# Three of four mixes as diagonal products on TensorE, and another order of prefixes and slots

### What does this kernel compute?

```
x = x + fp8(layernorm(x)) @ fp8(ctx) + mask          # 4 batches of 256 x 256
t = layernorm(x).reshape(1024, 256)
scores = softmax(t @ gate_w.T)                       # 16 experts
weights, indices = top_k(scores, 2)
for e in range(16):
    w_e = sum(where(indices == e, weights, 0), -1)
    y += swiglu(t, w1[e], w3[e], w2[e]) * w_e[:, None]   # inner width 176
z = swiglu(t, sw1, sw3, sw2)                         # shared expert, inner width 352
return x + (y + z).reshape(x.shape)
```

### Which lines change?

Batches 1 to 3 are no longer mixed by VectorE. ScalarE writes twelve 128 x 128 diagonal matrices of the softmax weights (into space of the expert weights, by then used up), PE multiplies them with the rows of `y_buf` and sums in PSUM, and VectorE adds the sum to x: one add for batch 1, one for batch 2, two for batch 3, whose sum starts on top of its shared result. Batch 0 is mixed as before. In the front, prefixes, slots, two low splits and one shared product change places on PE and VectorE, and in the expert loop the low split of step 14 goes and step 5 gets a second one.

```diff
-LO_AT = {-1: 1, **{s: 2 - s % 2 for s in range(RAW)}, **{s: 1 for s in range(RAW, E - 1)}}
+LO_AT = {-1: 1, **{s: 2 - s % 2 for s in range(RAW)}, RAW - 3: 2, **{s: 1 for s in range(RAW, E - 2)}}
...
+        w_diag = hi_raw[:, 0:(NT - 2) * TOPK * P].rearrange("p (i k m) -> p i k m", i=NT - 2, k=TOPK)
...
+        rows_ps = {1: bank[0], 2: bank[1]}
+        last_ps = [bank[4], bank[6]]
...
+            def row_diag(b):                                   # ScalarE
+                for i in (2 * b, 2 * b + 1):
+                    for k in range(TOPK):
+                        last = a.activation(w_diag[:, i - 2, k, :], ident[:, :], ACT.Copy, scale=weight[:, i, k:k + 1])
+                last.then_inc(diag_made, 1)
...
-            for n in range(LAST_BATCH, SHK * B):
-                shared_silu(n)
+            shared_silu(LAST_BATCH)
+            shared_silu(LAST_BATCH + 1)
+            act.wait_ge(weights_made, 1)
+            row_diag(1)
+            shared_silu(LAST_BATCH + 2)
+            row_diag(2)
+            row_diag(3)
...
+            def add_rows(b):                                   # VectorE
+                dve.wait_ge(rows_mixed, b)
+                dve.wait_ge(z_added, b + 1)
+                xb = x1[:, 2 * b:2 * b + 2, :].rearrange("p h d -> p (h d)")
+                v.tensor_tensor(xb, xb, rows_ps[b][:, :], ALU.add).then_inc(mixed, 2)
+
+            def add_last(h):
+                dve.wait_ge(rows_mixed, B - 1 + h)
+                xi = x1[:, NT - 2 + h, :]
+                v.tensor_tensor(xi, xi, last_ps[h][:, h * D:(h + 1) * D], ALU.add).then_inc(mixed, 1)
...
             choose(0)
             round_x(2)
+            round_ctx(3)
             slots(0)
-            round_ctx(3)
+            shared_mul(0)
             attend(2)
             attended_moments(2)
-            shared_mul(0)
+            choose(1)
             round_x(3)
-            choose(1)
             shared_mul(1)
+            slots(1)
             attend(3)
             attended_moments(3)
             shared_mul(2)
-            slots(1)
             choose(2)
             slots(2)
             shared_mul(3)
-            down_lo(0)
+            down_lo(0, 1)
             add_z(0)
             choose(3)
-            down_lo(1)
+            down_lo(2)
             slots(3)
-            down_lo(2, 3, 4)
+            down_lo(3, 4)
...
             mix(0)
-            mix(1)
-            mix(2)
-            add_z(B - 1)
-            mix(B - 1)
+            add_rows(1)
+            add_rows(2)
+            add_last(0)
+            add_last(1)
...
+            def mix_rows(b, h, to, first):                     # TensorE
+                for k in range(TOPK):
+                    last = mm(to[:, h * D:(h + 1) * D], w_diag[:, 2 * b + h - 2, k, :], y_buf[:, b, h, k, :],
+                              start=(first and k == 0), stop=(k == TOPK - 1))
+                return last
...
             shared_up(2)
+            prefix(1)
             attention(3)
             turn_t(4)
             turn_t(5)
-            prefix(1)
             gate_logits(4)
             gate_logits(5)
             shared_up(3)
+            prefix(2)
             shared_down(0)
             turn_t(6)
             turn_t(7)
-            prefix(2)
             gate_logits(6)
             gate_logits(7)
+            shared_up(4)
             prefix(3)
-            shared_up(4)
             shared_up(5)
...
             shared_down(B - 1)
+            for b in range(1, B - 1):
+                pe.wait_ge(diag_made, b)
+                pe.wait_ge(y_loaded[b], 16)
+                mix_rows(b, 0, rows_ps[b], True)
+                mix_rows(b, 1, rows_ps[b], True).then_inc(rows_mixed, 1)
+            pe.wait_ge(diag_made, B - 1)
+            pe.wait_ge(y_loaded[B - 1], 16)
+            for h in range(2):
+                mix_rows(B - 1, h, last_ps[h], False).then_inc(rows_mixed, 1)
```

More of the change, by code:

```diff
@@ L195, in build @@
         mixed, out_stored = sem("mixed"), sem("out_stored")
+        weights_made, diag_made, rows_mixed = sem("weights_made"), sem("diag_made"), sem("rows_mixed")
         dve_link, pool_link = sem("dve_link"), sem("pool_link")
@@ L679, in soft_weights @@
                 link(v.reciprocal(total, total))
-                link(v.tensor_tensor(weight, soft[:, :, E:E + TOPK], total.unsqueeze(2).broadcast_to([P, NT, TOPK]), ALU.mult))
+                v.tensor_tensor(weight, soft[:, :, E:E + TOPK], total.unsqueeze(2).broadcast_to([P, NT, TOPK]), ALU.mult) \
+                    .then_inc(weights_made, 1)
+            def add_rows(b):
[7 more added lines that the diff above has]
+                v.tensor_tensor(xi, xi, last_ps[h][:, h * D:(h + 1) * D], ALU.add).then_inc(mixed, 1)
             def mix(b):
                 tiles = (2 * b, 2 * b + 1)
+                dve.wait_ge(weights_made, 1)
                 dve.wait_ge(y_loaded[b], 16)
@@ L884, in shared_down @@
                         m, w0 = SHC[k], DC * SUP + k * D
-                        last = mm(z_ps[:, h * D:(h + 1) * D], h_plain[0:m, sh_slot(SHK * b + k), h * P:(h + 1) * P],
-                                  sw[0:m, w0:w0 + D], start=(k == 0), stop=(k == SHK - 1))
+                        last = mm((z_ps if b < B - 1 else last_ps[h])[:, h * D:(h + 1) * D], h_plain[0:m, sh_slot(SHK * b + k), h * P:(h + 1) * P],
+                                  sw[0:m, w0:w0 + D], start=(k == 0), stop=(k == SHK - 1 and b < B - 1))
                 last.then_inc(sd_done, 1)
```

### What did one profiled run look like?

One profiled execution on the slowest core, in us unless ns is written; L12 is line 12 of the kernel. 1 busy time (PEld: TensorE's weight loads), 2 busy tenths in 40 slices (PEclk: granted clock), 3 DMA queues, 4 the chain that ended last, 5 costly groups with the idle time before them and its releaser, 6 DMA issues.

```text
span 154.8 us, 2762 instructions
## 1 busy us (share of the span) xinstructions
PE 119.8 (77%) x737; PEld 101.0 (65%) x737; DVE 111.9 (72%) x319; ACT 95.0 (61%) x261; POOL 86.1 (56%) x119
## 2 busy tenths in 40 slices
PE   0266024996995899889999999988999999887710
PEld 0124012874884678666687899978999999875500
DVE  1977899869956949967898899994656555413694
ACT  3343972961758769787875667774667776665000
POOL 6799604208367776287757778885455555561000
PEclk9999999999998579999999999999999999999996
DMA  5899999999999992452134347443433210002963
GB/s 176 271 386 387 319 331 320 254 404 397 403 395 397 403 349 84 132 62 56 48 91 128 103 135 168 137 114 105 121 91 76 79 48 5 0 0 67 373 244 132
DMA packets 21359, 30.14 MB, mean 195 GB/s; under 512 B 7288, under 2 KB 15676, under 8 KB 21216
## 3 DMA queue, kind: packets, MB, share of 16 engines
q1 hardware_dynamic: 17328, 24.68, 47.3%
q0 software_dynamic: 4016, 5.29, 12.5%
HBM read 20.43 MB, written 13.33 MB: 218 GB/s over the span
## 4 chain that ended last, share of the span: by engine, by line
PE 52%; DVE 23%; issue 7%; POOL 6%; DMA 5%; ACT 4%; DVEq 0%; POOLq 0%; SPq 0%; ACTq 0%
PE bank L1001 14%; PE bank L872 8%; PE bank L990 4%; PE bank L1014 4%; PE bank L979 4%; DVE x L689 4%; PE bank L885 4%; DVE r L560 2%; DMA lo_raw<-y_pairs 2%; PE bank L1032 2%; PE bank L1028 2%; PE bank L1031 2%; PE bank L1029 2%; PE bank L1030 2%; PE bank L857 2%
## 5 line engine op out<-in xcount | busy, mean ns | idle before, releaser
L326 POOL DMA_INDIRECT y_pairs<-mx,ints x31 | 35.0, 1128 | 21.7 <-ACT mx L503 12.5
L872 PE MATMUL bank<-r,sw 128*128 128x256 f32 (+1 forms) x96 | 26.8, 433 | 2.7 <-DVE h_plain L604 2.7
L1001 PE MATMUL bank<-w_hi,xT 128*128 (+1 forms) x92 | 24.0, 342 | 1.1 <-DVE w_lo L590 1.1
L872 PEld LDWEIGHTS bank<-r,sw 128*128 128x128 f32 (+1 forms) x96 | 19.3, 209 | 7.7 <-DVE h_plain L604 3.9
L308 POOL DMA_INDIRECT x_slots<-r x16 | 16.3, 1020 | 9.7 <-issue 5.0
L488 ACT ACTIVATE q_ctx<-bank 128x176 f32<-128x176 f32 x31 | 9.8, 317 | 15.3 <-PE bank L1001 12.4
L320 POOL DMA_INDIRECT x_slots<-r,ints x14 | 14.7, 1047 | 7.0 <-issue 3.7
L779 DVE TENSOR_TENSOR q_ctx<-q_ctx,bank 128x176 f32<-128x176 f32 x31 | 10.4, 337 | 10.4 <-ACT q_ctx L488 9.7
L392 ACT ACTIVATE r<-x,small 128x256 f32<-128x256 f32 x16 | 8.7, 593 | 14.3 <-POOL small L300 14.3
L1001 PEld LDWEIGHTS bank<-w_hi,xT 128*128 128x128 f32 x92 | 14.9, 189 | 1.5 <-issue 1.3
L1001 PE MATMUL bank<-w_lo,xT 128*128 (+1 forms) x46 | 14.8, 322 | 0.0
(11 more groups left out here) (139 smaller groups left out, 306.6 us busy)
## 6 DMA issues: line engine op xcount, KB each, us to landing
lo_raw<-weights_dram SPq DMA_DIRECT2D x16, 480.0 KB, 11.9
x_slots<-lo_raw SPq DMA_DIRECT2D x1, 4144.0 KB, 23.3
xg<-x_slots SPq DMA_DIRECT2D x31, 128.0 KB
hi_raw<-weights_dram SPq DMA_DIRECT2D x16, 128.0 KB, 12.1
lo_raw<-y_pairs SPq DMA_DIRECT2D x4, 512.0 KB, 5.0
sw<-shared_dram SPq DMA_DIRECT2D x1, 1088.0 KB, 8.7
x<-x_dram SPq DMA_DIRECT2D x4, 256.0 KB, 2.9
r<-context_dram SPq DMA_DIRECT2D x2, 512.0 KB, 6.6
```

What stands on the lines that cost most here:

```text
L326: pool.indirect_dma_start(y_dram, bass.IndirectOffsetOnAxis(ap=dest_of[:, j:j + 1], axis=0), yo[:, j % YSLOT, :], None, bounds_check=TOPK ...
L872: last = mm(up_ps[n % 2][0:m, part * S:(part + 1) * S], sw[:, w0:w0 + m], xT_all[:, b, c, :], start=(c == 0), stop=(c == DC - 1))
L1001: last = mm(to, half[:, n % 2, c * P:(c + 1) * P], wt[:, bass.ds(e * row + c * UP, UP)], start=(q == 0), stop=(q == 3 * DC - 1))
```

### How fast was the old version?

| | us |
|---|---|
| measured, median of 3 | 157.32 |
| the profiled execution | 156.51 |
| its span | 154.8 |
| PE busy | 119.8 (77%) |
| VectorE (DVE) busy | 111.9 (72%) |
| ScalarE (ACT) busy | 95.0 (61%) |
| GpSimd (POOL) busy | 86.1 (56%) |

### Did it help?

The edit cost 1.4% of the run time.

The kernel became slower: 159.81 us (median of 4 runs, 158.39 to 160.93) for 157.31 (median of 4), ratio 1.0137, 95% interval 1.0106 to 1.0167. The forecast was 154.0 us. The profiled execution took 160.01 us for 156.51 before, its span is 157.2 us for 154.8.

The account below looks back on a forecast made before the run. The tail was taken as bound by a chain of shared products on PE, vector adds and the store; gains of 1.6 (tail), 0.9 (loop) and 0.8 (front) sum to 3.3 us, giving 154.0 us, between 152.7 and 155.3.

Parts of the forecast that it names:

- three gains: Tail, expert loop and front were to gain 1.6, 0.9 and 0.8 us, 3.3 us in sum.
- the low split: Expert loop: moving the last weight split to an earlier step closes a PE hole of 1.1 us, counted as 0.9.
- the mixes: Tail: twelve VectorE steps become 12 PE products, ending about 150.85 us for 152.52, 1.7 us earlier, 1.6 in the sum.
- the third, the front: Front: a shared product fills PE's 2.58 us idle, VectorE's work before the spill slots moves up; about 0.8 us gained.
- GpSimd places rows at 1.28 us apiece until 61.3, whatever comes earlier: Front: GpSimd's placements end at 61.3 us regardless; with some 2 us to land, they limit the gain to about 0.8.
- the hoped gain: Front: about 0.8 us, from VectorE's gate at 63.43, placements until 61.3 and some 2 us for the last to land.
- the strongest way to slower: Tail: short gaps cost PE its speed, 24 products from 144.73 take twice 236 ns each; 159.6 us, slower given 0.06.
- 12 products of the same shape: Tail: PE's mixes, in order behind the last shared product ending at 147.56, take 0.236 us each, until 150.4.
- PE as the tail's limit: Tail: PE instead of VectorE sets the end, at 150.4 us plus one last add of 0.45, about 150.85.
- ScalarE's diagonals as free: Tail: writing the diagonals falls into ScalarE's waits for PE and should cost nothing.
- The 0.2 us set aside for bunched stores: Tail: bunched stores may take back 0.2 us of the 1.7 us gain.
- The hole behind it: Expert loop: PE's groups at 101.78 and 104.89, behind a 0.90 split, leave a 1.1 us hole that should close.

### Why was the prediction wrong?

It forecast 154.0 us, 3.3 us faster, from three gains; the measured time is 159.81, 2.5 us slower. One gain came (the low split), one turned into a loss (the mixes), and the third, the front, became the main loss.

**Main cause: one move in the front.** VectorE makes the slot numbers of batch 1 ahead of the attention and moments of batch 3 instead of behind them. With that one move put back and all else of the change kept, the kernel took 156.72 us, ratio 0.9959 to the kernel before where the change has 1.0137. The new front alone, in the kernel before, made it 159.78 us.

How it costs: GpSimd works out scale and shift of batch 3's normalisation ahead of a row of thirteen placements, and for that it waits for VectorE's moments. The row starts at 46.50 us for 44.58 and its last placement issues at 62.56 for 60.35. Not all of it is the change's: the first load of x took 2.81 us for 2.43 before any changed instruction ran, and in two kernels that kept the old front the row started at 45.14 and 45.19 us. The one move is 1.10 us of the rest; with it put back the row starts at 45.78 and its last placement issues at 61.46. The rows land 2.4 us after the last issue, VectorE's gate on them runs at 65.07 for 63.43, and the shared expert's last up product, behind the gate, begins at 66.29 for 64.64. By then PE has idled 2.18 us for 0.54, its granted clock falls to 0.50, which is 1.2 GHz, and eight records take 3.41 us for 1.97. So in the two traces the front is late by 3.09 us: 1.64 from the gate and 1.44 from the clock. With the one move put back the gate runs at 63.93, PE idles 1.50 us, the clock stays at 1.00, and the first expert product comes at 70.96 us, as with the old front (70.45 to 71.27 in three kernels). So 1.10 us of delay at the last placement cost 2.58 us: the gate waits for that placement, and the clock fell on top of it.

**The step that failed there** was "GpSimd places rows at 1.28 us apiece until 61.3, whatever comes earlier". The rate is about right (1.34 us on average over the row after the change, 1.31 before), but the start of the row was taken as given. It hangs on VectorE's moments of batch 3 through the normalisation on the same GpSimd queue, and the change puts 0.83 us of other work ahead of them. An earlier slot number of batch 1 is worth nothing, since its placements stand behind that normalisation in the queue. The size of the hoped gain was too large as well: the rows land 2.4 us after the last issue, and the gate stood 0.64 us behind that landing (62.79 by the first load of slots, 63.43 for the gate), so no more than 0.64 was to be had instead of 0.8. The forecast's own figures don't give 0.8 either: 61.3 and 2 us for the landing are 63.3, which is 0.1 ahead of the gate.

**The clock.** The forecast saw PE's clock as the strongest way to slower, but in the tail, where the granted clock stayed at 1.00; that its 159.6 us for that case lies near the measured time is luck. The clock fell in the front. Nine products that nobody reads, put into PE's idle gap there, kept it at 1.00; the eight records took 1.97 us again and the kernel 157.51 us, ratio 1.0029 for 1.0137, though the placements were as late as ever. By median spans that is 155.75 us for 157.15, and the 1.4 us agree with the 1.44 us of the eight records. So the clock is more than half of the time lost inside the span (at most 1.85 us, over the 155.3 of the kernel before), and it is a consequence of the late gate. The Trainium skill, in "TensorE: Matmul & The Clock Gate", section "The HAM clock gate", lists two states of the clock, idle at 1.2 GHz and busy at 2.4 GHz. The trace agrees with the two levels: 1.00 over 64 to 66 us, 0.50 over 68 to 70 us behind the idle gap. The change also mended an idle stretch of PE: at the old place of the last prefix PE had idled 2.58 us, with a granted clock of 0.61 over 50 to 58 us where it is now 1.00. Nothing came of it, since the gate on the placements lies behind it.

**The mixes: the sign was wrong, by a count.** The step was "12 products of the same shape" at 236 ns each behind the shared product, which got 1.7 us out of the tail. There are 12 products, but each of 128x256 f32 is two records; the 12 records of the shared product that gave the 236 ns were six products. PE works 5.34 us on 24 records behind the shared product, where 2.83 was forecast. The tail from the last expert product to the last add became 15.67 us for 15.05, 0.62 longer. With the mixes alone the kernel took 157.81 us, ratio 1.0027 (1.0000 to 1.0053). PE as the tail's limit, and ScalarE's diagonals as free, were right: the last diagonals were done at 148.39, PE came to them at 149.28. The 0.2 us set aside for bunched stores no run shows: from the last add to the end the change takes 2.12 us for 2.28. The Trainium skill states in "FP8 and Floating Point Precision", section "TensorE Precision Notes", that a true FP32 product takes four passes through the array. By an estimate from that page of the Trainium skill, four passes of 256 columns at 2.4 GHz are 0.43 us, and the trace has 0.44 us for the two records of a product.

**The low split was right.** The hole behind it closed: from first to last expert product 65.87 us for 67.02, 1.15 gained with 0.9 forecast. With the mixes alone, and the split in its old place, the stretch is 67.01; with the front put back and the split moved it is 65.84. That kernel took 156.68 us, ratio 0.9974 (0.9950 to 0.9998), so split and mixes together gain a little at most.

Three things stay open. Why the clock fell behind 2.18 us of idle time and held behind 1.50 us with the one move put back, no run shows, since none varied the length of the gap alone. Nor is every execution of the change alike: one of its four had a granted clock of 1.00, a span of 156.3 us and 158.39 us, the others 0.978 and spans from 157.1. And 0.9 us of the 2.5 us lost lies outside the span: measured time less span is 2.67 us in the change (median) and 1.72 in the kernel before. It was over 1.80 us only in kernels with the mixes on PE, but not in all their executions, and its cause is not known.

### What carries over to other kernels?

Before an instruction is moved up in an engine's order, ask whom it delays: follow not only the wait that it ends, but also the queue of the engine that serves what is now behind it, back to the row's first item. An idle stretch of PE ahead of a gate costs its own length and, if the clock falls, also the slower work behind it; read the granted clock in narrow windows around each new gap. Count records and not calls when work is moved to PE. Compare the span and the time outside it apart, over all executions, before two traces are set against each other.

### What did the hardware show that was not expected?

Nine products of constant tiles (18 records, 2.17 us) in a gap of a PE that had nothing to do made the kernel faster, with nothing else changed: the median span fell from 157.15 to 155.75 us, 0.9%. A product of 128x256 f32 costs 0.444 us at full clock, as much as a vector step of 0.45 us on the same 128x256 tile, so a mix on PE by diagonals was not cheaper than on VectorE.
